# Respacing TensorE's preparation products in a pipelined recurrence, and moving one softplus term from TensorE to VectorE

### Which function is being tuned?

```python
xz = x @ in_w                                   # x_ssm and z, 384 wide each
xc = silu(conv(x_ssm) + conv_b)
p = xc @ xproj_w                                # B (64), C (64), and one column for dt
dt = softplus(p[..., -1:] + dt_bias)
def step(h, ins):                               # 512 steps, state (384, 64)
    h = exp(A * dt) * h + dt * B * x
    y = einsum('bn,bdn->bd', C, h)
y = (y + D * xc) * silu(z);  out = y @ out_w    # then a residual, a layer norm,
                                                # and a router with a top-1 of 8 experts
```

### What does the change do?

Preparation and finishing products that stood two (or more) to a step are given one to a step: the last product of a group now stands one step later, and its readers stay at the steps where they were. The products are those of x and z (`in_w`), dt, C, B, the output (`out_w`) and the router. In the softplus TensorE forms three terms instead of four in `psP`; ln(1 + e), in `work_a`, is added by VectorE as it takes the sum out of `psP` into `dt`, which ScalarE copied before.

```diff
# ScalarE
-                elif s in (75, 78, 81):
-                    m = (s - 75) // 3
-                    after(act, dt_mm, b, m + 1)
-                    act.activation(dt[par][:, m, :], psP[:], ACT.Copy).then_inc(dt_ready.sem, 1)
# VectorE
+                elif s in (75, 78, 81):
+                    m = (s - 75) // 3
+                    after(dve, sp_ln, b, 1)
+                    after(dve, dt_mm, b, m + 1)
+                    dve.tensor_tensor(dt[par][:, m, :], psP[:], work_a[:, m, :], ALU.add).then_inc(dt_ready.sem, 1)
# TensorE, prepare
-                elif s in (62, 63):
...
-                    for m in ((0, 1), (2,))[s - 62]:
-                        mm = pe.matmul(psP[:], xproj_qr[:, m, :], xc[:, m, :], start=(m == 0), stop=(m == M3 - 1))
-                    if s == 63:
+                elif s in (62, 63, 64):
+                    m = s - 62
...
+                    mm = pe.matmul(psP[:], xproj_qr[:, m, :], xc[:, m, :], start=(m == 0), stop=(m == M3 - 1))
+                    if m == M3 - 1:
                         mm.then_inc(dtr_mm.sem, 1)
...
-                elif 72 <= s < 72 + 3 * M3 and (s - 72) % 3 < 2:
+                elif 72 <= s < 72 + 3 * M3:
                     m, part = divmod(s - 72, 3)
                     if part == 0:
                         after(pe, bT_ready, b, 1)
                         after(pe, dt_ready, b, m)
                         after(pe, sp_round, b, 1)
-                        after(pe, sp_ln, b, 1)
                         pe.matmul(psP[:], ident[:], work_b[:, m, :], start=True, stop=False)
+                    elif part == 1:
                         pe.matmul(psP[:], ident_neg[:], rounded[:, m, :], start=False, stop=False)
                     else:
-                        pe.matmul(psP[:], ident[:], work_a[:, m, :], start=False, stop=False)
                         pe.matmul(psP[:], ident[:], relu_x[:, m, :], start=False, stop=True).then_inc(dt_mm.sem, 1)
# TensorE, finish
-                elif s in (107, 109):
+                elif s in (107, 108, 109, 110):     # one chunk of 128 tokens each, instead of two
...
-                elif s == 124:
+                elif s in (124, 125):               # router: two chunks each, instead of four
...
```

More of the change, by code:

```diff
@@ L880, in prepare @@
                     after(act, conv, b, (TAPS - 1) * (m + 1))
-                    after(act, dt_mm, b, 0)
+                    after(act, dt_ready, b, 0)
                     act.activation(work_a[:, m, :], xc[:, m, :], ACT.Tanh).then_inc(conv_tanh.sem, 1)
@@ L1558, in prepare @@
                     transpose_half(n1, xn, 1, psP[0:KP, :])
[L1559 to L1577, removed]
-                elif s in (62, 63):
-                    if s == 62:
+                elif s in (47, 48, 50, 51, 53, 54):
+                    m, k = divmod(s - 47, 3)
+                    if k == 0:
+                        after(pe, n1.T, b, KT)
+                        after(pe, conv, b, (TAPS - 1) * m)
+                    mm = pe.matmul(psP[:], in_w_sb[:, k, m * P:(m + 1) * P], xnT[:, k, :], start=(k == 0), stop=(k == KT - 1))
+                    if k == KT - 1:
+                        mm.then_inc(x_mm.sem, 1)
+                elif s in (56, 57, 59, 60, 90, 91, 93, 94):
+                    c, k = {56: (0, 0), 57: (0, 1), 59: (1, 0), 60: (1, 1), 90: (2, 0), 91: (2, 1), 93: (3, 0), 94: (3, 1)}[s]
+                    if k == 0:
+                        if c == 0:
+                            after(pe, conv, b, (TAPS - 1) * M3)
+                        elif c == 2:
+                            after(pe, uT_ready, b, M3)
+                        else:
+                            after(pe, z_gate, b, c)
+                    mm = pe.matmul(psP[:, 0:DI], xnT[:, k, c * P:(c + 1) * P], in_w_sb[:, k, DI:2 * DI],
+                                   start=(k == 0), stop=(k == KT - 1))
+                    if k == KT - 1:
+                        mm.then_inc(z_mm.sem, 1)
+                elif s in (62, 63, 64):
+                    m = s - 62
+                    if m == 0:
@@ L1580, in prepare @@
                         after(pe, z_gate, b, 2)
                         after(pe, xc_ready, b, 1)
-                    for m in ((0, 1), (2,))[s - 62]:
-                        mm = pe.matmul(psP[:], xproj_qr[:, m, :], xc[:, m, :], start=(m == 0), stop=(m == M3 - 1))
-                    if s == 63:
+                    mm = pe.matmul(psP[:], xproj_qr[:, m, :], xc[:, m, :], start=(m == 0), stop=(m == M3 - 1))
+                    if m == M3 - 1:
                         mm.then_inc(dtr_mm.sem, 1)
-                elif s in (66, 67):
-                    if s == 66:
+                elif s in (66, 67, 68):
+                    m = s - 66
+                    if m == 0:
@@ L1588, in prepare @@
                         after(pe, sp_lin, b, 2 * M3)
-                    for m in ((0, 1), (2,))[s - 66]:
-                        mm = pe.matmul(psP[0:NS, :], xproj_c[:, m, :], xc[:, m, :], start=(m == 0), stop=(m == M3 - 1))
-                    if s == 67:
+                    mm = pe.matmul(psP[0:NS, :], xproj_c[:, m, :], xc[:, m, :], start=(m == 0), stop=(m == M3 - 1))
+                    if m == M3 - 1:
                         mm.then_inc(c_mm.sem, 1)
-                elif s == 69:
-                    after(pe, c_copied, b, 1)
-                    for c in range(TC):
+                elif s in (69, 70):
+                    if s == 69:
+                        after(pe, c_copied, b, 1)
+                    for c in (2 * (s - 69), 2 * (s - 69) + 1):
@@ L1598, in prepare @@
                                            start=(m == 0), stop=(m == M3 - 1))
-                    mm.then_inc(b_mm.sem, 1)
-                elif 72 <= s < 72 + 3 * M3 and (s - 72) % 3 < 2:
+                    if s == 70:
+                        mm.then_inc(b_mm.sem, 1)
+                elif 72 <= s < 72 + 3 * M3:
                     m, part = divmod(s - 72, 3)
@@ L1633, in finish @@
                     mm.then_inc(gT_mm.sem, 1)
-                elif s in (107, 109):
[L1635 to L1642, removed]
+                elif s in (107, 108, 109, 110):
+                    c = s - 107
+                    if c % 2 == 0:
+                        after(pe, gT_ready, b, M3)
+                        after(pe, resid1, b, c // 2)
+                    for m in range(M3):
+                        mm = pe.matmul(psP[:, (c % 2) * D:(c % 2 + 1) * D], gyT[:, m, c * P:(c + 1) * P], out_w_sb[:, m, :],
+                                       start=(m == 0), stop=(m == M3 - 1))
+                    if c % 2:
+                        mm.then_inc(outp.sem, 1)
                 elif s in (120, 122):
@@ L1649, in finish @@
                     transpose_half(n2, xr, k, psP[0:KP, :])
-                elif s == 124:
+                elif s in (124, 125):
                     after(pe, n2.T, b, KT)
-                    for c in range(TC):
+                    for c in (2 * (s - 124), 2 * (s - 124) + 1):
                         for k in range(KT):
@@ L1656, in finish @@
                         mm = pe.matmul(psP[:, c * E:(c + 1) * E], ones_row[:], router_b_sb[0:1, :], start=False, stop=True)
-                    mm.then_inc(route_mm.sem, 1)
+                    if s == 125:
+                        mm.then_inc(route_mm.sem, 1)
                 elif s == 127:
```

### What does the profiler show before the change?

One profiled execution on the slowest core, in us unless ns is written; L12 is line 12 of the kernel. 1 busy time (PEld: TensorE's weight loads), 2 busy tenths in 40 slices (PEclk: granted clock), 3 DMA queues, 4 the chain that ended last, 5 costly groups with the idle time before them and its releaser, 6 DMA issues.

```text
span 7221.9 us, 118963 instructions
## 1 busy us (share of the span) xinstructions
PE 6267.6 (87%) x39876; PEld 4702.3 (65%) x39877; DVE 5434.2 (75%) x6099; ACT 4666.7 (65%) x8596; POOL 4135.8 (57%) x2489
## 2 busy tenths in 40 slices
PE   6889989989989989989989994896888888888888
PEld 4788888788788788788788784562443343343344
DVE  4898898898898898898898895224666666666666
ACT  5989889889889889889899893232222222322322
POOL 4999999999999999999999994120000000000000
PEclk9999999999999999999999997997888888888888
DMA  1111211111111121121121123211211121121121
GB/s 54 65 69 68 70 68 67 69 67 68 67 69 68 65 71 68 64 72 68 64 72 68 64 75 85 52 37 39 44 29 34 33 40 34 30 43 29 31 46 29
DMA packets 177543, 408.05 MB, mean 57 GB/s; under 512 B 18128, under 2 KB 136528, under 8 KB 144224
## 3 DMA queue, kind: packets, MB, share of 16 engines
q1 hardware_dynamic: 167200, 381.18, 18.1%
q0 software_dynamic: 9792, 20.10, 0.9%
HBM read 350.82 MB, written 50.40 MB: 56 GB/s over the span
## 4 chain that ended last, share of the span: by engine, by line
issue 46%; POOL 38%; PE 10%; DVE 3%; ACT 2%; SPq 1%; DMA 1%; POOLq 0%; DVEq 0%; ACTq 0%
POOL state L733 34%; PE psW L1726 3%; POOL b_diag L737 2%; DVE state L1111 2%; PE psY L1736 1%; POOL x_sorted L746 1%; PE psYT L1536 1%; PE psC L1726 1%; PE psD L1526 1%; POOL rows_in L718 1%; ACT decay L850 1%; ACT dT L861 1%; PE psD L1527 0%; PE psB L1749 0%; SPq L568 0%
## 5 line engine op out<-in xcount | busy, mean ns | idle before, releaser
L733 POOL TENSOR_TENSOR state<-state,c_ring 128x1024 f32<-128x1024 f32 x1536 | 3663.9, 2407 | 308.7 <-DVE state L1111 301.7
L1111 DVE TENSOR_TENSOR_SCAN state<-decay,psD 128x1024 f32<-128x1024 f32 x1536 | 3420.7, 2271 | 389.8 <-PE psD L1527 308.5
L850 ACT ACTIVATE decay<-dt,a_neg 128x511 f32<-128x511 f32 x3072 | 2039.7, 714 | 341.5 <-DVE state L1111 335.2
L1526 PE MATMUL psD<-ident,dT 128*128 128x128 f32 x9216 | 1574.2, 281 | 281.8 <-DVE state L1111 268.8
L861 ACT ACTIVATE dT<-uT,bT 128x384 f32<-128x384 f32 x3072 | 1708.7, 606 | 4.9 <-PE psD L1527 4.7
L1536 PE MATMUL psYT<-ident,state 128*128 128x128 f32 x12288 | 1628.4, 277 | 50.2 <-POOL state L733 40.0
L1536 PEld LDWEIGHTS psYT<-ident,state 128*128 128x128 f32 x12288 | 1414.5, 143 | 81.2 <-POOL state L733 80.7
L1526 PEld LDWEIGHTS psD<-ident,dT 128*128 128x128 f32 x9216 | 1117.8, 144 | 510.2 <-DVE state L1111 358.5
L689 POOL TENSOR_TENSOR rstd<-vare,neg_half 128x4 f32<-128x4 f32 x33 | 33.3, 1008 | 2187.4 <-DVE vare L1097 2187.4
L1527 PE MATMUL psD<-b_diag,uT 128*128 128x128 f32 x6144 | 1213.2, 280 | 0.0
L1527 PEld LDWEIGHTS psD<-b_diag,uT 128*128 128x128 f32 x6144 | 954.0, 196 | 0.0
(11 more groups left out here) (274 smaller groups left out, 6370.5 us busy)
## 6 DMA issues: line engine op xcount, KB each, us to landing
c_ring<-c_dram SPq DMA_DIRECT2D x256, 1024.0 KB, 4.7
parts_dram<-parts SPq DMA_DIRECT2D x34, 576.0 KB, 3.7
qs<-parts_dram SPq DMA_DIRECT2D x102, 192.0 KB, 6.1
ks<-parts_dram SPq DMA_DIRECT2D x102, 192.0 KB, 12.2
xt_in<-x_sorted SPq DMA_DIRECT2D x72, 96.5 KB, 1.9
h_in<-h_dram SPq DMA_DIRECT2D x17, 384.0 KB, 3.4
y_in<-y_tok SPq DMA_DIRECT2D x17, 384.0 KB, 4.0
w_sb<-w SPq DMA_DIRECT2D x4, 1536.0 KB, 20.0
```

Source lines behind the costliest of these rows:

```text
L733: pool.tensor_tensor(state[v % STATES][:], state[v % STATES][:], by, ALU.mult).then_inc(weighed.sem, 1)
L850: last = act.activation(decay[v % DECAYS][:, j, 1:T], dt[par][:, m, 1:T], ACT.Exp, scale=a_neg[:, m, n:n + 1])
L1111: dve.tensor_tensor_scan(flat(state[v % STATES]), flat(decay[v % DECAYS]), flat(psD[v % 2]), 0.0, ALU.mult, ALU.add).then_inc(scanned.sem, 1)
L1526: pe.transpose(psD[v % 2][:, j, c * P:(c + 1) * P], dT[n % DRIVES][:, c, m * P:(m + 1) * P], ident[:])
```

### How fast was the old version?

| What | Value |
|---|---|
| Time, median of 3 runs | 7237.9 us (7227.68 to 7248.73) |
| Profiled execution: own time, span | 7223.73 us, 7221.9 us |
| Recurrence in the span | 1,536 units, GpSimd's first at 113.7 us, last at 4413.3 us |
| Window 1112 to 1145 us (softplus): busy | PE 32.47, ACT 31.66, POOL 26.43, DVE 24.55 of 33 |
| Window 1145 to 1193 us: busy | PE 42.67, ACT 46.50, POOL 47.94, DVE 45.80 of 48 |
| Window 1193 to 1236 us (gate, output): busy | PE 41.68, ACT 37.60, POOL 37.51, DVE 36.29 of 43 |
| GpSimd's C products (L733) | 3663.9 us busy, 308.7 us idle before them |

### Faster or slower?

New time over old: 1.0177, so slower.

The changed kernel takes 7365.54 us (median, 7363.82 to 7369.65), against 7237.38 us for the kernel before in the same comparison: a ratio of 1.0177, 95% interval 1.016 to 1.0195, or 128 us more.

The account below looks back on a forecast made before the run. GpSimd limits mostly, TensorE in the softplus, VectorE, held by TensorE's products, in finishing steps. About 3 us lost against net 0.5 us won, discounted to 1.3 us a batch; 16 batches give 20 us: 7258 us, between 7215 and 7295 us.

Parts of the forecast that it names:

- 1.3 at the output: Output products of one pair end 1.97 us later; VectorE's further wait for TensorE absorbs 0.64 us, 1.3 us remains lost.
- up to 1.75 at the router: Router's products end 1.97 us later, VectorE already waits 1.73 us, GpSimd then idles 2.33 us: up to 1.75 us more.
- 1 at dt: ScalarE loses three copies, but dt products end a step later for its unmoved reader: an estimated 1 us lost.
- 1.5 in the softplus: Softplus: three products instead of four, less VectorE's wait, gain 0.5 us for each of three groups, about 1.5 us a batch.
- the discount: About 3 us lost against a net 0.5 us won, cut to 1.3 us a batch, as buffered states may hide part.
- The period of 8.9 us for three steps: Softplus: three steps with three products take 8.5 us instead of 9.4 us; VectorE's wait takes back some 0.4 us.

### Why was the prediction wrong?

The forecast was slower by 20 us, 7258 us at the likeliest with 7295 us as the upper bound. The way was right, and one of its reasons too: readers that did not move held VectorE. But the measured time is 7365.54 us, 128 us more than before. In a batch the forecast had 2.55 us of loss (1.3 at the output, up to 1.75 at the router and 1 at dt, less 1.5 in the softplus) and discounted them to 1.3 us; the scans of the recurrence lost 8.56 us. Two steps failed outright, the missing term and the discount; of the other terms some were off in size, and one was near by luck.

**A term was missing, and it is about half of the loss.** The sum had no entry for the x products, and gave no reason for that. Their respacing does no harm where it stands: the scans behind them even start some 0.5 us earlier. But that shifts VectorE against GpSimd. Five steps behind the last x product, VectorE's silu product, which reads two SBUF tensors, and GpSimd's multiplication of states exclude each other. Before, VectorE got its turn when the multiplication in progress ended, and the product took 2.15 us; after, it let one more 2.35 us multiplication pass and took 5.08 us. TensorE, waiting behind it, idled 3.02 us and then ran at the granted clock of 0.50. Within four steps the scans lost 4.3 us. With the x products alone put back the kernel took 7303.51 us, 62 us less than the changed one, and the silu product was 2.1 us again; with the x products alone respaced in the old kernel it took 7277.45 us, 40 us more, and the product was about 5 us. With the z products alone put back it stayed at 5 us and the time at 7350.55 us: they are not the cause. With the gate ahead of the silu product TensorE no longer waited for the gate, the silu product still took 4.6 us, and the time was 7363.22 us: TensorE's late z product is not needed for the loss.

The Trainium skill, SBUF — State Buffer, section "Who interferes with whom", says that a VectorE instruction with two SBUF inputs contends with a GpSimd instruction that reads SBUF. The trace agrees: 2.15 and 5.08 us for one operation. The same section of the Trainium skill holds that an instruction with at most one SBUF input, outside the two-port modes, does not contend; the additions into `dt`, one input in PSUM, took 0.69 us in all 48 cases, 45 of them during a GpSimd multiplication. The same section of the Trainium skill also says that the order of issue decides which of the two blocks; here VectorE's record starts 1.1 us before GpSimd's third multiplication, which ran first, and the measurement decides.

**The discount, to 1.3 us in a batch "as buffered states may hide part", was wrong.** At the output the first pair of products ends a step later; 1.3 us was forecast for its reader's hold, and the scans lost 1.25 us there, none of it hidden. With the products of dt, C, B, the output and the router put back the kernel took 7305.68 us, 60 us less, and the output's loss was gone. The second pair, which the sum left out, cost only 0.1 us, though its reader waits 0.9 us longer: not every hold is lost. Without the discount the forecast would have been 41 us, still far from 128.

**The router's size was near, and by luck.** "Up to 1.75 us more" was forecast, a figure whose working is not given, because GpSimd idles 2.33 us behind the router; the scans lost 1.6 us there, and 1.3 us after five more steps. But the idle did not grow: it is 2.3 us in every batch, where before it was 2.33 us in some batches and nothing in every second one. Nor is the late product shown to be the cause. With the products put back the reader waited 1.8 us instead of 3.15, but the scans still lost 1.2 of the 1.3 us; this stays open.

**"I estimate 1 us lost" for the late dt product was near its size, but C and B had no term.** ScalarE waited 0.8 us a batch for the dt product, a wait not listed before. Over the ten steps of these three products, however, the scans lost 2.5 us. With the three put back, together with the output and the router, they still lost 1.3 us there; the cause of that part is open.

**The softplus was small, as forecast, and a gain.** The period of 8.9 us for three steps (8.5 us of TensorE's time and 0.4 us for VectorE's wait) was measured as 8.94 us. The gain of 1.5 us a batch was too high: the scans gain 0.5 us over these ten steps. The first of the three groups starts with a loss of 0.8 us, as VectorE waits for the addition before any step has become shorter. Alone the softplus part took 7229.0 us, ratio 0.9985 (0.9974 to 0.9996), some 8 us less.

The main cause of the 128 us is thus the respacing: 62 us hang on the x products, which set off the exclusion of VectorE's silu product and GpSimd's multiplication (5.08 us instead of 2.15 us), and 60 us on the five groups dt, C, B, output and router, whose readers were left a step too early. Of these five, the output's 1.4 us a batch and about 1.3 us around dt, C and B are seen to come back in the scans, the router's hardly. In the recurrence of the profiled executions the same two runs are 54 and 50 us shorter, of 132.7 us; some 29 us come back with neither alone. Each was measured with the other in place, and how they work on each other is open.

### What carries over to other kernels?

When a product is moved to a later step, ask whether its in-order reader should move with it; here a reader left in its place held its engine, and 1.25 us of one such hold came back whole when the product was put back. No run here moved the readers instead. Before a respacing, look for a VectorE operation with two SBUF inputs beside a GpSimd operation that reads SBUF: compare the longest with the shortest duration of one operation on one tile, since here a shift of half a microsecond elsewhere turned 2.1 us into 5.1 us. A table of the start of one repeated operation in both traces, step by step, found this place; the sums of busy times did not point to it.

### What did the runs show of the hardware that was not expected?

- VectorE's silu product, asking during a GpSimd multiplication, got the next turn when 0.51 to 0.58 us were left of it, and had to let another 2.35 us multiplication pass when 0.62 to 1.16 us were left. The waiting engine is not simply served next. The time left is no rule, either: a small operation with two SBUF inputs, asking 0.76 to 0.84 us before the end, took 0.81 to 0.85 us in seven batches and 3.16 to 3.22 us in six. What decides is open.
- The exclusion works in both directions: GpSimd's multiplication took 3.88 us instead of 2.35 us when VectorE went first, and its 128x128 `b_diag` 1.87 us instead of 0.36 us.
- After 3.02 us of idle TensorE was granted 0.50 of its clock from 1106 to 1112 us, and 1.00 again from 1113 us. A wait of one engine thus came back as a slower product: 1.65 us for a pair that took 0.85 us at full clock. So it went in all 15 batches, after 2.7 to 3.0 us of idle; before, with 0.3 us of idle, the clock stayed at 1.00 in all 15.
